# Whole block numbers in TensorE's list, three slots for weighed rows, and tile-wise elu in a graph network

## The chip, the cores and the metric

The kernel runs on one core of a Trainium2 chip. The metric is the device time in microseconds (us) of one execution. The engines are called PE (TensorE), VectorE (DVE in rows), ScalarE (ACT), POOL (GpSimd) and SP (SyncE).

## The reference, cut to what matters

Four residual graph layers run one after the other over 3125 nodes with 128 columns and 100,000 edges sorted by target node. The first three (two plain convolutions, a convolution with eight relations, a gated mean) are cut here; the last is an attention network of three layers (`W1`, `W2` with 8 heads of 64 columns, `W3` with one head of 128):

```python
def _gat_layer(x, src, dst, W, a_src, a_dst, b, heads, concat):
    h = (x @ W).reshape(n, heads, -1)
    al_src = jnp.sum(h * a_src[None], axis=-1)
    al_dst = jnp.sum(h * a_dst[None], axis=-1)
    e = jax.nn.leaky_relu(al_src[src] + al_dst[dst], NEG_SLOPE)
    emax = jax.ops.segment_max(e, dst, num_segments=n)
    ex = jnp.exp(e - emax[dst])
    den = jax.ops.segment_sum(ex, dst, num_segments=n)
    alpha = ex / (den[dst] + 1e-16)
    out = jax.ops.segment_sum(h[src] * alpha[:, :, None], dst, num_segments=n)
    out = out.reshape(n, -1) if concat else out.mean(axis=1)
    return out + b
...
h = jax.nn.elu(_gat_layer(x, src, dst, W1, a_src1, a_dst1, b1, HEADS, True))
h = jax.nn.elu(_gat_layer(h, src, dst, W2, a_src2, a_dst2, b2, HEADS, True))
out = _gat_layer(h, src, dst, W3, a_src3, a_dst3, b3, 1, False)
```

## The kernel before, in words

The nodes lie in 25 blocks (the code says windows; arrays hold 26) of 128 nodes. The edges lie in tiles of 128; a tile that reaches into a second block is visited twice, 808 visits in all, and four visits are a batch, 202 batches. A "pass" goes over all batches once; there are three that gather: the norm pass (relations) and two att8 passes (attention layers 1 and 2, rows of 528 columns: 512 of features, 16 of attention terms).

A pass is written out by hand as one stream per engine, with semaphores between them. Each stream runs 4 batches, then a loop of 33 turns over 6 batches, then a tail for the last two sums (`loop_turns`, L380 to L388; the loop is L385). In a batch:

- SP loads the target numbers of the tiles. POOL gathers the source rows, one indirect transfer a visit (L653), into 12 slots.
- VectorE turns the targets into one-hot columns (L1651). PE multiplies them with the block's per-node values (`look_up`, matmul L1082): that looks a value of the target node up for each edge. VectorE joins the three parts of the looked-up values (`join_look_up`, L1656).
- VectorE builds the one-hot rows that sum edges into nodes (L1682 in attention; L1675 with the weight in the norm pass) and multiplies the gathered rows with their weights (`weigh_rows`, L1687 to L1694) into one of two slots of `rows_w`; it first waits until the sums of two batches ago are done.
- PE sums the weighed rows of the batch two ago into a bank of PSUM for the block (`sum_row`, matmul L1100, two halves of 260 columns a row). In rows 0 and 2 of a batch it waits until the block's bank is free (L1092). ScalarE copies finished banks out.

PE has to know each visit's block. A list `step_pack` in SBUF holds one number per batch, packed in the setup on VectorE: for the batch itself and for the batch two ago the first block as 5 bits and three steps of one bit. PE loads one number a batch into a register and takes it apart (`windows_of`, L390 to L401, the load is L392):

```python
for at_bit in (0, BATCH_BITS):
    found.append((packed >> at_bit) & (2 ** PASS_BITS - 1) if at_bit else packed & (2 ** PASS_BITS - 1))
    for k in range(BATCH - 1):
        found.append(found[-1] + ((packed >> (at_bit + PASS_BITS + k)) & 1))
```

`visit` (L1104) then does, row by row, a sum of the batch two ago and a look-up of this one.

After each att8 pass VectorE divides by the denominators (product L1182), adds the bias and works out elu over the whole array of 26 x 512 columns (L1733 to L1746), eight blocks at a time with ScalarE's exponential (L859) in between. Only then does the next dense stage begin (h2 after the first attention pass, h3 after the second): a loop over 26 tiles in which VectorE copies a tile to one of two staging slots (L1717), PE transposes it (L1134), ScalarE copies the transposes (L829), PE multiplies (L1147) and ScalarE copies the product out (L835 to L847).

## Time and profile before

| | us |
|---|---|
| runs | 5505.32, 5517.63, 5524.84 (median 5517.63) |
| the profiled execution, its whole time | 5494.53 |
| its span, first to last instruction | 5492.7 |

The stages of the span, cut at times read from the timeline, with the busy time of PE and VectorE and the clock granted to PE (1.00 is 2.4 GHz):

| stage | us | PE busy | VectorE busy | PEclk |
|---|---|---|---|---|
| setup of lists and matrices | 872.0 | 505.1 | 784.2 | 0.96 |
| two convolutions | 315.0 | 295.9 | 74.4 | 0.97 |
| dense rel and self | 77.0 | 70.5 | 12.2 | 0.92 |
| norm pass | 1049.0 | 620.0 | 432.8 | 0.50 |
| layer norm, mean, dense h1 | 318.0 | 223.1 | 131.8 | 0.83 |
| first att8 pass | 1089.0 | 866.8 | 823.0 | 1.00 |
| denominators, bias, elu | 69.0 | 0.0 | 55.3 | 0.53 |
| dense h2 | 107.0 | 106.0 | 10.8 | 0.98 |
| preparation | 28.0 | 2.0 | 13.7 | 0.54 |
| second att8 pass | 1092.0 | 869.6 | 824.2 | 1.00 |
| denominators, bias, elu | 69.0 | 0.1 | 55.4 | 0.51 |
| dense h3 | 38.0 | 37.2 | 10.8 | 0.94 |
| third attention layer | 369.7 | 295.8 | 320.6 | 0.94 |

The table shows where the span goes, not what sets each stage's length: a busy share of 0.8 can be an engine that waits, or one whose instructions arrive late.

### The profile page before, as it was taken

The numbers are of one execution on the slowest core, as the hardware profiler recorded it, in microseconds if no ns is written. First come the engines' busy times: TensorE is split into PE (matmuls) and PEld (weight loads), VectorE is DVE, ScalarE is ACT, GpSimd is POOL, SyncE is SP. The second block draws the span as 40 slices with busy tenths as digits, with TensorE's granted clock in tenths as the row PEclk, the third lists the DMA queues.
The fourth block names the chain that finished last, engine by engine and source line by source line (L and its number), as shares of the span: only waits on it lengthen the run. The fifth ranks groups of instructions, "written<-read, shape, count | busy, mean of one in ns | idle before, by whom it ended". The sixth has DMA issues, their size and how long they took to land.

```text
span 5492.7 us, 100786 instructions
## 1 busy us (share of the span) xinstructions
PE 3892.0 (71%) x18840; PEld 2782.4 (51%) x18841; DVE 3549.0 (65%) x9152; ACT 937.1 (17%) x2494; POOL 2466.8 (45%) x2488
## 2 busy tenths in 40 slices
PE   6555557995555556587777777774777777774788
PEld 3321115864444444375555555554555555553688
DVE  8959995213444444434777777774477777777698
ACT  8702452021000000014000000002100000001554
POOL 0000000005777777500666666660376666672343
PEclk9979999995555555598999999997899999997899
DMA  2001236752332222262777777770577777773233
GB/s 59 2 2 49 91 115 247 283 202 82 77 77 76 76 77 76 57 263 97 223 223 224 224 223 224 224 219 23 160 227 224 224 223 224 224 224 93 93 136 109
DMA packets 329862, 820.44 MB, mean 149 GB/s; under 512 B 67152, under 2 KB 186912, under 8 KB 316961
## 3 DMA queue, kind: packets, MB, share of 16 engines
q0 software_dynamic: 155136, 489.97, 30.2%
q1 hardware_dynamic: 174625, 329.21, 17.9%
q8 instruction: 53, 0.87, 0.1%
q14 instruction: 48, 0.39, 0.0%
HBM read 748.34 MB, written 70.61 MB: 149 GB/s over the span
## 4 chain that ended last, share of the span: by engine, by line
PE 46%; DVE 29%; issue 14%; ACT 5%; DMA 2%; DVEq 2%; POOL 1%; ACTq 0%; SPq 0%; POOLq 0%
PE banks L1100 29%; PE banks L976 7%; DVE arena L1694 7%; DVE looked_up_values L1656 3%; PE banks L954 3%; PE banks L1147 3%; DVE arena L1393 2%; DVE arena L1182 2%; DVE arena L1608 1%; DVE factor L1687 1%; DVE arena L1611 1%; DVE arena L1675 1%; DVE x_cur L1439 1%; ACT arena L700 1%; DVE arena L1690 1%
## 5 line engine op out<-in xcount | busy, mean ns | idle before, releaser
L1100 PE MATMUL banks<-arena 128*128 128x260 f32 (+1 forms) x8080 | 2331.2, 424 | 874.2 <-issue 477.8
L1100 PEld LDWEIGHTS banks<-arena 128*128 128x128 f32 x8080 | 1506.1, 214 | 1494.8 <-issue 1288.2
L653 POOL DMA_INDIRECT arena<-att_table,visit_src x1616 | 1527.7, 945 | 676.7 <-issue 377.3
L653 POOL DMA_INDIRECT arena<-rel_table,visit_rel_row x808 | 768.2, 951 | 1526.2 <-DVEq L1639 1258.5
L1694 DVE TENSOR_TENSOR arena<-arena,banks 128x1024 f32<-128x1024 f32 x808 | 949.8, 1217 | 42.2
L809 ACT ACTIVATE arena<-banks 128x260 f32 (+3 forms) x125 | 40.2, 363 | 3168.7 <-PE banks L1100 3168.7
L1682 DVE TENSOR_TENSOR arena<-banks,visit_dst 128x512 f32<-128x512 f32 x404 | 279.3, 691 | 435.4 <-PE banks L1100 435.3
L1656 DVE TENSOR_REDUCE looked_up_values<-banks 128x64 f32<-128x192 f32 (+1 forms) x606 | 192.2, 317 | 534.2 <-PE banks L1082 534.2
L1082 PE MATMUL banks<-parts,arena 128*128 x2424 | 485.0, 200 | 53.9 <-DVE arena L1651 49.3
L954 PE MATMUL banks<-arena 128*128 128x400 f16 x1184 | 276.8, 342 | 204.0 <-DVE arena L1393 115.5
L1082 PEld LDWEIGHTS banks<-parts,arena 128*128 128x128 bf16 x2424 | 271.6, 112 | 104.7 <-issue 57.7
L1393 DVE TENSOR_SCALAR arena<-iota_c,za 128x400 f16<-128x400 f16 x1184 | 323.6, 313 | 0.0
L954 PEld LDWEIGHTS banks<-arena 128*128 128x128 f16 x1184 | 68.9, 98 | 411.9 <-issue 411.5
L1675 DVE TENSOR_SCALAR arena<-iota_col,visit_dst,coef 128x128 f32<-128x128 f32 x808 | 235.1, 362 | 39.3 <-DVE coef L1669 39.0
L1390 DVE TENSOR_TENSOR arena<-iota,za 128x256 f16<-128x256 f16 x592 | 244.8, 414 | 0.2 <-DVE banks L1382 0.2
L616 POOL TENSOR_TENSOR arena<-uf,arena 128x3200 f32<-128x3200 f32 x25 | 153.5, 6142 | 174.0 <-DMA arena<-target_rows 174.0
L871 PE MATMUL banks<-arena 128*128 128x200 f16 x792 | 163.4, 360 | 86.1 <-ACT arena L705 84.6
L1651 DVE TENSOR_SCALAR arena<-arena,iota_part 128x512 bf16<-128x512 f16 x606 | 214.1, 353 | 10.2 <-DMA arena<-visit_rows 10.2
L1054 PE MATMUL banks<-arena,ones 128*128 128x128 f32 x1250 | 151.1, 283 | 59.4 <-DVE arena L1611 59.4
L742 ACT ACTIVATE arena<-arena,uf 128x128 f32<-128x128 f32 x625 | 185.1, 387 | 18.0 <-DMA arena<-target_rows 14.4
L1054 PEld LDWEIGHTS banks<-arena,ones 128*128 128x128 f32 x1250 | 146.7, 198 | 64.6 <-DVE arena L1611 37.6
L1222 DVE TENSOR_SCALAR arena<-iota_deg,arena 128x200 f16<-128x200 f16 x792 | 177.0, 265 | 0.1
(283 smaller groups left out, 3911.9 us busy)
## 6 DMA issues: line engine op xcount, KB each, us to landing
arena<-c_matrix SPq DMA_DIRECT2D x36, 3200.0 KB, 10.5
arena<-visit_rows SPq DMA_DIRECT2D x606, 128.0 KB, 3.3
arena<-c_matrix SPq DMA_DIRECT2D x28, 1600.0 KB, 6.8
c_matrix<-arena SPq DMA_DIRECT2D x200, 200.0 KB, 1.9
arena<-att_table,visit_src POOLq DMA_INDIRECT x1616, 3.9
rel_table<-arena SPq DMA_DIRECT2D x26, 512.0 KB, 2.7
att_table<-arena SPq DMA_DIRECT2D x52, 256.0 KB, 2.0
arena<-rel_table,visit_rel_row POOLq DMA_INDIRECT x808, 2.5
```

The source lines that it names most:

```text
L653: pool.indirect_dma_start(rows_g[:, n % ROW_SLOTS, 0:cols], None, table, bass.IndirectOffsetOnAxis(ap=index[:, n:n + 1], axis=0)).then_inc ...
L954: last = pe.matmul(banks[:, bass.ds(bank, 1), 0:C_COLS], lo_hot[:, k, b, :], key_hot[:, k, b, :], start=False, stop=True, skip_group_check ...
L976: last = pe.matmul(banks[:, g % 2, 0:n * P], rows_of[:, h, 0:D], counts[:, 0:n * CW_BLOCK, h, :], start=(h == 0), stop=(what == "mean" and ...
L1054: last = pe.matmul(into, pe_rows, weights[:, :, h, :], start=(h == 0), stop=(j >= LOOP_W and h == WINDOWS - 1))
L1082: last = pe.matmul(banks[:, 4 + s, k * n_values:(k + 1) * n_values], onehot_t[:, s, k * P:(k + 1) * P], values[:, bass.ds(found[k], 1), 0: ...
L1100: last = pe.matmul(flat_banks[:, bass.ds(bank + 512 * x, cols)], onehot[:, s, k, :], row, start=False, stop=True, skip_group_check=True)
L1390: dve.tensor_tensor(lo_hot[:, k, :, :], iota_16[:, :].unsqueeze(1).to_broadcast([P, CB, P]), c_lo[:, bass.ds(n, 1), :].rearrange("p v b -> ...
L1393: last = dve.tensor_scalar(key_hot[:, k, b, :], iota_c[:, :], c_key[:, bass.ds(n, 1), b:b + 1].rearrange("p v b -> p (v b)"), None, ALU.is ...
L1656: dve.tensor_reduce(looked_up[:, :, 0:n_values], banks[:, 4 + s, 0:BATCH * 3 * n_values].rearrange("p (b c v) -> p b v c", b=BATCH, c=3), ...
L1675: dve.tensor_scalar(onehot[:, s, k, :], iota_col[:, :], visit_dst[:, bass.ds(b * BATCH + k, 1)], coef[:, k:k + 1], ALU.is_equal, ALU.mult) ...
L1682: dve.tensor_tensor(onehot[:, s, :, :], iota_ps.unsqueeze(1).to_broadcast([P, BATCH, P]), of_batch(visit_dst, b).unsqueeze(2).to_broadcast ...
L1694: dve.tensor_tensor(rows_w[:, s, k:k + AT_ONCE, 0:HC].rearrange("p b (h c) -> p b h c", h=HEADS), rows_g[:, r * BATCH + k:r * BATCH + k + ...
```

## The change

The list now holds the four block numbers of one batch whole, five bits each; the packing in the setup becomes one copy and three multiply-adds. `windows_of` goes. PE loads a batch's number (`load_list`) one batch ahead, after row 1 of the batch before (`AHEAD_ROW = 1`), keeps it for the sums two batches later, and takes one block number (`window_of`) or the one bit that picks the bank (`bank_of`) out where it is used. At the head of each turn of the loop it loads three numbers: of the two batches before and of the first one.

`rows_w` and `onehot` get three slots, chosen by the batch's number modulo three, and VectorE waits for the sums of the batch three ago instead of two. Some setup arrays move into the arena to make room, which grows from 26400 to 28912 columns.

The product with the reciprocal denominators, the bias and elu leave the end of the att8 passes (maximum and reciprocal of the denominators stay). In h2 and h3 VectorE now does them per tile: `shape` (product, bias, minimum with 0) writes into the staging slot, ScalarE takes the exponential (`raise_low`), and `bend` (subtract 1, maximum) closes the tile, one tile behind `shape`. Three semaphores are new.

```diff
-BATCH_BITS = PASS_BITS + BATCH - 1
+BATCH_BITS = PASS_BITS * BATCH
...
+    if what in ("h2", "h3"):
+        out.update({"shaped": 2 * W, "low_made": W, "low_raised": W})
...
-        rows_w = arena[:, 19856:24016].rearrange("p (s b c) -> p s b c", s=2, b=BATCH)
-        onehot = arena[:, 24016:25040].rearrange("p (s b c) -> p s b c", s=2, b=BATCH)
+        rows_w = arena[:, 19856:26096].rearrange("p (s b c) -> p s b c", s=3, b=BATCH)
+        onehot = arena[:, 26096:27632].rearrange("p (s b c) -> p s b c", s=3, b=BATCH)
...
+        low_rows = g_flat[:, 0:2 * HC].rearrange("p (s c) -> p s c", s=2)
...
-        def windows_of(eng, b):
-            packed = eng.value_load(step_pack[0:1, b:b + 1] if isinstance(b, int) else step_pack[0:1, bass.ds(b, 1)],
-                                    min_val=0, max_val=2 ** (2 * BATCH_BITS) - 1)
-            found = []
-            for at_bit in (0, BATCH_BITS):
-                found.append((packed >> at_bit) & (2 ** PASS_BITS - 1) if at_bit else packed & (2 ** PASS_BITS - 1))
-                for k in range(BATCH - 1):
-                    found.append(found[-1] + ((packed >> (at_bit + PASS_BITS + k)) & 1))
-            windows = [nc.s_assert_within(eng.snap(w), 0, WINDOWS - 1, skip_runtime_bounds_check_because="the packed list holds windows only")
-                       for w in found]
-            return windows[:BATCH], windows[BATCH:]
...
-            if what == "att8":
-                return [(setup_rows[:, 0:n * HC], ACT.Exp, 1.0) for n in elu_parts()]
...
+                    def raise_low(w, s):
+                        act.wait_ge(sem("low_made"), before(phase, "low_made") + w + 1)
+                        act.activation(low_rows[:, s, :], low_rows[:, s, :], ACT.Exp).then_inc(sem("low_raised"), 1)
                     def tile(w, s, turn, last):
+                        if what in ("h2", "h3") and (not isinstance(w, int) or w + 2 < W):
+                            raise_low(w + 2, s)
                         if not last:
                             copy_tile(w + 1, 1 - s)
                         copy_product(w, s, turn)
...
+                    def first_tiles():
+                        if what in ("h2", "h3"):
+                            raise_low(0, 0)
+                            raise_low(1, 1)
+                        copy_tile(0, 0)
+                    loop_tiles(act, first_tiles, tile)
...
+                    def load_list(b):
+                        return pe.value_load(step_pack[0:1, b:b + 1] if isinstance(b, int) else step_pack[0:1, bass.ds(b, 1)],
+                                             min_val=0, max_val=2 ** BATCH_BITS - 1)
+                    def window_of(packed, k):
+                        found = (packed >> (PASS_BITS * k)) & (2 ** PASS_BITS - 1) if k else packed & (2 ** PASS_BITS - 1)
+                        return nc.s_assert_within(pe.snap(found), 0, WINDOWS - 1, skip_runtime_bounds_check_because="the packed list holds windows only")
+                    def bank_of(packed, k):
+                        found = (packed << (10 - PASS_BITS * k)) & 1024 if PASS_BITS * k <= 10 else (packed >> (PASS_BITS * k - 10)) & 1024
+                        return nc.s_assert_within(pe.snap(found), 0, 1024, skip_runtime_bounds_check_because="one bit")
...
+                    def sum_row(b, r, turn, k, bank):
-                        bank = nc.s_assert_within(pe.snap((found[k] & 1) << 10), 0, 1024, skip_runtime_bounds_check_because="one bit")
-                        if k % 2 == 0:
-                            pe.wait_ge(sem("sums_free"), found[k + 1] + (at["sums_free"] + 1))
-                            pe.sem_inc(sem("sum_begun"), 1)
...
-                            last = pe.matmul(flat_banks[:, bass.ds(bank + 512 * x, cols)], onehot[:, s, k, :], row,
+                            last = pe.matmul(flat_banks[:, bass.ds(bank + 512 * x, cols)], onehot[:, r, k, :], row,
...
+                    def visit(b, s, r, turn, two_ago, this, ahead):
+                        following = None
                         for k in range(BATCH):
-                            sum_row(b - 2, s, (r - 2) % 3, turn - (r < 2), two_ago, k)
-                            if not LOOK_UPS_FIRST:
-                                look_up(b, s, this, (k,))
-                    def last_sums(b, s, r, turn):
-                        for x in range(2):
-                            two_ago, _ = windows_of(pe, b + x)
-                            for k in range(BATCH):
-                                sum_row(b - 2 + x, (s + x) % 2, (b - 2 + x) % 3, (b - 2 + x) // 3, two_ago, k)
-                    loop_turns(pe, visit, last_sums)
+                            if two_ago is not None:
+                                if k % 2 == 0:
+                                    pe.wait_ge(sem("sums_free"), window_of(two_ago, k + 1) + (at["sums_free"] + 1))
+                                    pe.sem_inc(sem("sum_begun"), 1)
+                                sum_row(b - 2, (r - 2) % 3, turn - (r < 2), k, bank_of(two_ago, k))
+                            if this is not None:
+                                look_up(b, s, k, window_of(this, k))
+                            if ahead is not None and k == AHEAD_ROW:
+                                following = load_list(ahead)
+                        return following
+                    lists = [None, None, load_list(0)]
+                    for b in range(4):
+                        lists.append(visit(b, b % 2, b % 3, b // 3, lists[b], lists[b + 2], b + 1 if b < 3 else None))
+                    with pe.Fori(0, (NB - 4) // 6) as i:
+                        lists = [load_list(i * 6 + 2 + k) for k in range(3)]
+                        for k in range(6):
+                            lists.append(visit(i * 6 + 4 + k, k % 2, (k + 4) % 3, i * 2 + (k + 4) // 3, lists[k], lists[k + 2], i * 6 + 5 + k if k < 5 else None))
+                    for b in (NB, NB + 1):
+                        visit(b, b % 2, b % 3, b // 3, load_list(b - 2), None, None)
...
-            packed, of_one, step_of = group_f[:, 0:NB + 2], visit_dst[:, 0:NB], visit_type[:, 0:NB]
-            step(dve.tensor_copy(of_one, by_batch[:, 0:NB, 0]))
-            for k in range(BATCH - 1):
-                tt(step_of, by_batch[:, 0:NB, k + 1], by_batch[:, 0:NB, k], ALU.subtract)
-                step(dve.scalar_tensor_tensor(out=of_one, in0=step_of, scalar=float(2 ** (PASS_BITS + k)), in1=of_one, op0=ALU.mult, op1=ALU.add))
-            step(dve.memset(packed[:, 0:2], 0.0))
-            step(dve.tensor_copy(packed[:, 2:NB + 2], of_one))
-            step(dve.scalar_tensor_tensor(out=packed[:, 0:NB], in0=of_one, scalar=float(2 ** BATCH_BITS), in1=packed[:, 0:NB], op0=ALU.mult, op1=ALU.add))
+            packed = group_f[:, 0:NB]
+            step(dve.tensor_copy(packed, by_batch[:, 0:NB, 0]))
+            for k in range(1, BATCH):
+                step(dve.scalar_tensor_tensor(out=packed, in0=by_batch[:, 0:NB, k], scalar=float(2 ** (PASS_BITS * k)), in1=packed, op0=ALU.mult, op1=ALU.add))
...
                     def weigh_rows(b, s, r, turn):
-                        if later(b, 2):
-                            dve.wait_ge(sem("sum_ready"), at["sum_ready"] + b * BATCH - BATCH)
-                        dve.tensor_tensor(onehot[:, s, :, :], iota_ps.unsqueeze(1).to_broadcast([P, BATCH, P]),
+                        if later(b, 3):
+                            dve.wait_ge(sem("sum_ready"), at["sum_ready"] + b * BATCH - 2 * BATCH)
+                        dve.tensor_tensor(onehot[:, r, :, :], iota_ps.unsqueeze(1).to_broadcast([P, BATCH, P]),
                                           of_batch(visit_dst, b).unsqueeze(2).to_broadcast([P, BATCH, P]), ALU.is_equal)
...
+                    def shape(w, s):
+                        if later(w, 2):
+                            dve.wait_ge(sem("tile_transposed"), at["tile_transposed"] + w - 1)
+                        tile = tile_in[:, s:s + 1, 0:HC]
+                        dve.tensor_tensor(tile.rearrange("p w (h c) -> p w h c", h=HEADS),
+                                          wide[:, bass.ds(w, 1), 0:HC].rearrange("p w (h c) -> p w h c", h=HEADS),
+                                          wide[:, bass.ds(w, 1), HC:HC + HEADS].unsqueeze(3).to_broadcast([P, 1, HEADS, HID]), ALU.mult
+                                          ).then_inc(sem("shaped"), 1)
+                        dve.wait_ge(sem("shaped"), w * 2 + (at["shaped"] + 1))
+                        dve.tensor_tensor(tile, tile, bias_wide[:, att - 1, :].unsqueeze(1), ALU.add).then_inc(sem("shaped"), 1)
+                        dve.wait_ge(sem("shaped"), w * 2 + (at["shaped"] + 2))
+                        dve.tensor_scalar(low_rows[:, s:s + 1, :], tile, 0.0, None, ALU.min).then_inc(sem("low_made"), 1)
+                    def bend(w, s):
+                        dve.wait_ge(sem("low_raised"), at["low_raised"] + w + 1)
+                        tile = tile_in[:, s:s + 1, 0:HC]
+                        dve.scalar_tensor_tensor(out=tile, in0=low_rows[:, s:s + 1, :], scalar=-1.0, in1=tile, op0=ALU.add, op1=ALU.max
+                                                 ).then_inc(sem("tile_staged"), 1)
+                    def stage_bent(w, s, turn, last):
+                        shape(w, s)
+                        if later(w, 1):
+                            bend(w - 1, 1 - s)
+                        if last:
+                            bend(w, s)
+                    loop_tiles(dve, lambda: None, stage_bent if what in ("h2", "h3") else stage)
...
-                    heads = wide[:, :, 0:HC].rearrange("p w (h c) -> p w h c", h=HEADS)
-                    tt(heads, heads, den.unsqueeze(3).to_broadcast([P, W, HEADS, HID]), ALU.mult)
-                    tt(wide[:, :, 0:HC], wide[:, :, 0:HC], over_windows(bias_wide[:, att - 1, :]), ALU.add)
-                    w = 0
-                    for n in elu_parts():
-                        part = wide[:, w:w + n, 0:HC]
-                        low = setup_rows[:, 0:n * HC].rearrange("p (w c) -> p w c", w=n)
-                        step(dve.tensor_scalar(low, part, 0.0, None, ALU.min))
-                        ask()
-                        step(dve.scalar_tensor_tensor(out=part, in0=low, scalar=-1.0, in1=part, op0=ALU.add, op1=ALU.max))
-                        w += n
```

## Rows read from the trace of the kernel before

**Rows 1.** Costliest groups of the page: busy and mean ns, idle before and releaser.

```profile
L1100 PE MATMUL banks<-arena 128*128 128x260 f32 (+1 forms) x8080 | 2331.2, 424 | 874.2 <-issue 477.8
...
L1682 DVE TENSOR_TENSOR arena<-banks,visit_dst 128x512 f32<-128x512 f32 x404 | 279.3, 691 | 435.4 <-PE banks L1100 435.3
...
L1082 PE MATMUL banks<-parts,arena 128*128 x2424 | 485.0, 200 | 53.9 <-DVE arena L1651 49.3
```

**Rows 2.** Instructions of line 385: ns min/median/max, first and last start in us.

```profile
L385 PEldq COMPARE_BRANCH  x33: 79/218/218, 1314.8 to 2305.1; - x33
...
L385 PEldq COMPARE_BRANCH  x33: 79/218/218, 2670.0 to 3710.7; - x33
```

**Rows 3.** Sequencer instructions of lines 1092, 1082 and 1100, whole run.

```profile
L1092 PEldq ALU_OP  x3636: 32/36/36, 1273.2 to 5012.3; - x192
L1092 PEldq FUSED_REGOPS  x1818: 40/46/77, 1273.5 to 5012.4; - x182
...
L1082 PEldq ALU_OP  x4848: 36/36/36, 1269.2 to 5006.2; - x194
L1082 PEldq FUSED_REGOPS  x2424: 46/59/65, 1269.4 to 5006.3; - x187
...
L1100 PEldq ALU_OP  x2424: 32/36/36, 1274.0 to 5013.0; - x187
```

**Rows 4.** Sequencer instructions of lines 392 and 1092 from 3103.9 to 3105.08.

```profile
L392 PEldq FUSED_REGOPS  x2: 46/104/161, 3103.9 to 3104.4; - x2
L392 PEldq TENSOR_LOAD <-step_pack x1: 297/297/297, 3104.0 to 3104.0; - x1
...
L1092 PEldq ALU_OP  x3: 32/36/36, 3104.7 to 3104.9; - x3
L1092 PEldq FUSED_REGOPS  x1: 46/46/46, 3105.0 to 3105.0; - x1
```

**Rows 5.** Timeline of POOL: start, duration, instruction, idle before and releaser.

```profile
3300.32 0.94 POOL L653 DMA_INDIRECT arena<-att_table,visit_src  x1 [0.30 <-issue]
...
3303.29 0.94 POOL L653 DMA_INDIRECT arena<-att_table,visit_src  x1 [0.77 <-DVE arena L1694]
```

**Rows 6.** Timeline from the end of the first attention pass to h2's end.

```profile
3725.89 14.03 DVE L1182 TENSOR_TENSOR arena<-arena 128x13312 f32<-128x13312 f32 x1
...
3789.11 1.97 PE L1134 MATMUL banks<-ident,arena 128*128 128x128 f32 x8 [69.56 <-DVE arena L1717]
...
3790.91 4.63 PE L1147 MATMUL banks<-w_h,arena 128*128 128x264 f32 x16
...
3895.88 0.50 DVE L1462 TENSOR_REDUCE peak<-ab 128x8 f32<-128x208 f32 x1 [15.46 <-ACT ab L847]
```

**Rows 7.** Groups by line with shapes apart: busy us, mean ns, idle before.

```profile
L1182 DVE TENSOR_TENSOR arena<-w_h,arena 128x512 f32<-128x512 f32 x10 | 6.9, 692 | 1.6 <-DMA arena<-in_L_gnn_a_dst 1.3
...
L1745 DVE SCALAR_TENSOR_TENSOR arena<-arena 128x1024 f32<-128x1024 f32 x2 | 2.5, 1225 | 2.4 <-ACT arena L859 2.4
...
L859 ACT ACTIVATE arena<-arena 128x1024 f32<-128x1024 f32 x2 | 2.1, 1057 | 10.6 <-DVEq L1178 10.6
...
L1743 DVE TENSOR_SCALAR arena<-arena 128x1024 f32<-128x1024 f32 x2 | 1.4, 694 | 0.1
```

**Rows 8.** Timeline of VectorE through the second denominator stretch and h3.

```profile
5021.71 14.03 DVE L1182 TENSOR_TENSOR arena<-arena 128x13312 f32<-128x13312 f32 x1
...
5101.88 0.43 DVE L1717 COPY arena<-arena 128x512 f32 x1 [0.93 <-PE banks L1134]
...
5122.64 3.62 DVE L1182 TENSOR_TENSOR x_cur<-x_cur,rows 128x3328 f32<-128x3328 f32 x1 [4.46 <-ACT ab L835]
```

**Rows 9.** Waits of PE over the run: us in total, times, longest.

```profile
PE banks L1100 <- issue: 477.8, 666, 1.4
```

**Rows 10.** Timeline of PE where the self stage begins.

```profile
1243.59 0.69 PE L1134 MATMUL banks<-ident,arena 128*128 128x128 f32 x2 [2.95 <-DVE arena L1717]
```

**Rows 11.** That stretch: PE, PEld, DVE, ACT, POOL busy, PEclk, DMA share, GB/s.

```profile
1242.80:1249.60 6.80, 5.86 (x23) 4.75 (x23) 2.14 (x10) 3.76 (x15) 0.00 (x0) 0.50 0.19 77
```

More of the change, by code:

```diff
@@ L672, in functions_after @@
                 return norm
-            if what == "att8":
-                return [(setup_rows[:, 0:n * HC], ACT.Exp, 1.0) for n in elu_parts()]
             return []
-        def elu_parts():
-            most = 8
-            return [min(most, W - w) for w in range(0, W, most)]
         @block.scalar
@@ L1073, in _ @@
                     flat_banks = banks[:, :, :].rearrange("p k c -> p (k c)")
-                    def look_up(b, s, found, rows):
-                        for k in rows:
-                            if k == 0:
-                                if later(b, 2):
-                                    pe.wait_ge(sem("joined"), at["joined"] + b - 1)
-                                pe.wait_ge(sem("onehot_turned"), at["onehot_turned"] + b + 1)
-                            last = pe.matmul(banks[:, 4 + s, k * n_values:(k + 1) * n_values], onehot_t[:, s, k * P:(k + 1) * P],
-                                             values[:, bass.ds(found[k], 1), 0:n_values], start=True, stop=True)
-                            if k == BATCH - 1:
-                                last.then_inc(sem("looked_up"), 1)
@@ L1098, in sum_row @@
                         for x in range(halves):
[L1099 to L1100 removed]
+                            row = rows_g[:, r * BATCH + k, 0:D] if what == "norm" else rows_w[:, r, k, x * HALF:(x + 1) * HALF]
+                            last = pe.matmul(flat_banks[:, bass.ds(bank + 512 * x, cols)], onehot[:, r, k, :], row,
@@ L1689, in weigh_rows @@
                         dve.tensor_tensor(coef_ps, factor[:, :, 0:HEADS], factor[:, :, HEADS:2 * HEADS], ALU.max).then_inc(sem("coef_made"), 1)
-                        dve.tensor_tensor(rows_w[:, s, :, HC:HC + HEADS], factor[:, :, 0:HEADS], factor[:, :, HEADS:2 * HEADS], ALU.max
+                        dve.tensor_tensor(rows_w[:, r, :, HC:HC + HEADS], factor[:, :, 0:HEADS], factor[:, :, HEADS:2 * HEADS], ALU.max
                                           ).then_inc(sem("coef_made"), 1)
```

46 lines of the change are left out of this document (21 added, 25 removed).

## The prediction

> **What bounds the kernel now.** The loops of the three gather passes take 990.3, 1040.7 and 1040.5 us, over half of the span [rows 2] (the third, not shown there, repeats the second); so they come first. In the list of costliest groups the sum matmuls (L1100) are busy 424 ns each, and before them PE idles 874 us, most of it ended by "issue": it waited for nothing that another engine does. VectorE waits 435 us, all of it for those matmuls [rows 1]. So in a pass neither VectorE nor a transfer holds PE; PE's own instruction stream does. The branch that closes PE's loop gives the pace: from the first to the last of 33 it is 32 iterations of six batches, so 30.95 us an iteration in the first pass and 32.52 in the two others [rows 2].
>
> What fills an iteration shows when one line's sequencer instructions are listed. Over the three passes the line that waits for a free bank (L1092, reached in two rows of a batch's four) issues 3636 register operations and 1818 fused ones: 9 per batch with sums (606 of them). A look-up (L1082) issues two and one, a summed row (L1100) one before its matmuls [rows 3]. In one batch the list load (L392) starts its address at 3103.9, and the first operation of L1092 starts at 3104.7. From spacings of this kind I take 0.75 us for a load with what belongs to it. The three ALU operations and the fused one behind it start at 3104.7 to 3105.0: one each 0.1 us, though each is only 32 to 46 ns long [rows 4]. PE's sequencer is thus never idle in a pass, and 0.1 us per register operation is the price that counts. (Trainium skill, Perfetto Trace Analysis, section on sequencer-only instructions: the profiler reports the execution alone, not fetch and decode. These rows agree. Priced by durations instead, the operations would weigh a third, and the two long passes would come out at about no gain; the spacing decides.)
>
> The third view is the timeline of the gathers. A gather that nothing holds takes 0.94 us behind 0.30 us of issue, 1.25 us with rounding; others wait longer in front, as 0.77 us for VectorE to free a slot [rows 5]. 24 gathers need 30.0 us: a floor below all three iterations, 0.95 us under the first pass and 2.5 us under the others.
>
> The last view is the timeline at the end of an attention pass. VectorE starts on the denominators' product at 3725.89, and PE's first product starts at 3790.91; the stage's products are done at 3895.88 [rows 6]. Nearly all of those 65.0 us are VectorE and ScalarE in turns, with PE idle; the second time it is the same.
>
> **The change, part by part.**
>
> *Loads of the list.* Before, six loads an iteration. A list loaded ahead isn't carried over the loop's edge: three loads at its head, then one in each of five batches, eight in all. Two more at 0.75 us: **+1.5 us an iteration**. Loading ahead hides nothing, since the stream runs in order and is the bound.
>
> *Operations.* Before, a batch needs the 9 at L1092. Now a bank's wait needs shift, mask and add, 3 each. But a value that the loop's body has once worked out isn't worked out again: a summed row issues one ALU operation for its bank, although its block number is a chain of shifts and adds, because L1092 had it [rows 3]. Block numbers 1 and 3 of the batch two ago were worked out for its look-ups, two batches earlier. In four batches of six that lies in the same iteration, and each wait costs one add: 9 become 2. In the first two they become 6. The first look-up loses its shift (-1). Taking one bit of the packed word for the bank needs a shift of its own in the first two rows (+2), one in the fourth that is kept too (0), and perhaps one by zero in the third (0 or 1). So -6 or -5 operations in four batches, -2 or -1 in two: 28 or 22 an iteration, **-2.8 or -2.2 us**. The fused operations left get shorter (59 ns at L1082 with a step more, 46 at L1092 without [rows 3]): some 13 ns in nine of a batch, at most -0.4 in all after what is counted. Net: -2.8 - 0.4 + 1.5 = -1.7, or -2.2 - 0.4 + 1.5 = -1.1; I take **-1.4 us**, the middle, because no row tells a shift by zero from none.
>
> *The two attention passes:* 32.52 - 1.4 = 31.1 us, still above the gather floor of 30.0. 33 iterations x 1.4 x 2 = **-92 us**.
>
> *The first pass:* 30.95 - 1.4 = 29.55 falls below the floor, so gathers bind next, at about 30.05. 33 x 0.9 = **-30 us**; the rest of the saving turns into PE's waits for rows.
>
> *Three slots for weighed rows.* VectorE may build its one-hots for batch b as soon as batch b-3 is summed. Its 435 us wait goes, but the next instruction, the joining of the look-ups (L1656), needs look-ups issued in the same visit as the sums it waited for. So the wait moves down by one instruction. **0.** Its cover is PE's stream; were that faster than VectorE's own work, two slots would have cost the 0.69 us of that one-hot a batch (such a step takes 692 ns [rows 7]).
>
> *Packing the list* in the setup: some five fewer small VectorE steps, beside PE's ordering matmuls: 0. Uncovered, under 3.5 us at 0.69 each.
>
> *Denominators, bias, elu by tiles.* The two stretches go. Instead, per tile, VectorE does a product and a sum of 512 (692 ns each), a minimum and a closing max (694 and 1224 ns for 1024 columns, so about 0.42 and 0.69), and ScalarE an exponential (1057 ns for 1024, so about 0.6) [rows 7]. One tile: 0.69 + 0.69 + 0.42 + 0.69 = 2.5 us, and 0.3 of gaps between dependent steps.
>
> In the second product stage (h2) a tile takes PE (3895.88 - 3790.91) / 26 = 4.0 us [rows 6]. Its transposes are at most 1.0 of that (half of the eight at 3789.11 [rows 6]), and VectorE's 2.8 must fit between two tiles' transposes, beside products of 3.0 or more; so the cover is only 0.2 us or more. Were it 0.3 short, 26 tiles would cost 8 us. ScalarE's 0.6 lies beside the closing step. Only the start is longer, because PE transposes tiles 0 and 1 before the first product: shapes of tiles 0 and 1 (1.9 each), closing 0 (0.7), transposes (1.0), shape 2 (1.9), closing 1 (0.7), transposes (1.0) make 9.1 us to the first product instead of 65.0. **-56 us.**
>
> In the third (h3) the closing copy of a tile's staging already stands 0.93 us waiting for the transposes that free its slot [rows 8]. That wait stays in the loop: shape (w+1) writes straight into the slot that the transposes of tile w-1 empty, and closing w-1 came right before. 2.8 + 0.9 = 3.7 us a tile; 25 x 3.7 + 9 of start and end = 101 us, against 5122.64 - 5021.71 = 100.9 now [rows 8]. **0**, with -15 (gaps free, 3.1 us a tile) to +15 (4.3, transposes twice as long).
>
> **Sum:** -92 - 30 - 56 + 0 = -178 us. The profiled execution took 5494.5 us in all, which makes 5316.5; the median of the runs shown is 23.1 us above it, so 5517.6 - 178 = **5340 us**.
>
> **The rivals.**
>
> *Gathers bind everywhere.* If the stream saves more than I count (operations that share a fused instruction, say), all passes end on the gather floor: 33 x (32.52 - 30.05) x 2 = -163, with -30 and -56: **5269 us**. For it: the floor is only 1 us below my figure. Against it: the loads are counted, not guessed. 0.12.
>
> *The clock.* At the loop's head PE now goes without matmuls for up to 1.4 us, the longest idle on issue today [rows 9], plus the 1.5 of two loads: 2.9 us, once per iteration. Outside the passes there is one gap of 2.95 us before a transpose at 1243.59, and over the 6.8 us from there on the granted clock is 0.50, the 1.2 GHz level [rows 10, 11]. If every head does that, 6.8 us pass at half speed. A batch has 8 sum matmuls and 4 look-ups, 8 x 0.424 + 4 x 0.2 = 4.2 us [rows 1], in 5.2 us of stream; so 6.8 us of stream need 5.5 of matmuls and get 3.4. Up to 2.1 us an iteration are lost, less what PE's queue takes up: 33 x 2.1 x 2 = 139. Half of it gives **5409 us**, all of it 5479. (Trainium skill, TensorE: Matmul & The Clock Gate, "Why this matters for your kernels": idle gaps between bursts of matmuls let the clock fall back. By that rule this rival would hold; rows 10 and 11 agree with it once.) 0.20.
>
> *Slower: nothing is reused.* If each shift and mask is issued anew, a batch saves one operation or none, and the two extra loads decide: -0.6 - 0.4 + 1.5 = +0.5 to 0 - 0.4 + 1.5 = +1.1 us an iteration; in 99 iterations +50 to +109; with -56 the time is 5512 to 5571, middle **5541 us**. It is decided at the first two operations of L1092 in the loop's third batch. Against it: the one ALU per summed row [rows 3]. 0.12.
>
> **How the numbers follow.** The forecast has 0.56. Range 5265 to 5450: it takes in the gather floor, the clock's middle case and the bounds of h3 and of the shift by zero, and leaves out the third rival and the end of the second, under 2 in 10. About 0.3% (17 us) is what a measurement of this kernel can tell from no change. Forecast, floor and clock are all faster; of the third rival I give 0.07 to slower, 0.04 to the same and the rest to faster. Faster 0.89, same 0.04, slower 0.07.
>
> **What would show it.** Right: the loop branch of PE at 31.1 us in the attention passes (30.8 to 31.4) and 30.0 to 30.1 in the first; 810 list loads (8 x 33 x 3, and 18 outside the loops) in place of 612; VectorE's wait for L1100 moved to the joining line; no gap between the attention pass and h2; VectorE's steps of h3 about as long as today's stretch and h3 together. Wrong: iterations at 33 us or more (no reuse), or at 30.0 throughout (floor); a granted clock under 0.95 in the attention passes; ScalarE loading tables in h2, which nothing here shows.

## The result and the profile after

The median fell from 5517.9 us (5505.32 to 5524.84, four runs) to **5254.44 us** (5250.88 to 5270.09, four runs): ratio 0.953, interval 0.9505 to 0.9556. That is 263 us, where 178 were forecast, and 11 us under the low end of the range. The sign was right; the size and the bound named for the attention passes were wrong.

Where it went, from the two profiled executions (spans 5492.7 and 5249.1; first and last starts as in the rows named):

| stretch | before | after | forecast | measured |
|---|---|---|---|---|
| loop of the first pass [rows 2] | 990.3 | 962.7 | -30 | -27.6 |
| loop of attention pass 1 [rows 2] | 1040.7 | 961.6 | -46 | -79.1 |
| loop of attention pass 2 | 1040.5 | 962.6 | -46 | -77.9 |
| denominators to the end of h2 [rows 6] | 170.0 | 115.2 | -56 | -54.8 |
| denominators to the end of h3 [rows 8] | 100.9 | 92.3 | 0 | -8.6 |
| from there to the end | 370.1 | 374.7 | 0 | +4.7 |
| the rest | | | 0 | -0.3 |
| span | 5492.7 | 5249.1 | -178 | -243.6 |

The loop's branch of the kernel after, one row a pass (ns min/median/max, first and last start):

```profile
L1125 PEldq COMPARE_BRANCH  x33: 76/208/208, 1313.8 to 2276.5; - x33
...
L1125 PEldq COMPARE_BRANCH  x33: 76/208/208, 2643.2 to 3604.8; - x33
...
L1125 PEldq COMPARE_BRANCH  x33: 76/208/208, 3804.3 to 4766.9; - x33
```

By 32, an iteration takes 30.08, 30.05 and 30.08 us: one value for all three, although the streams of the first pass and of the others differ [rows 2]. The waits of POOL tell why (us in total, times, longest), first after, then the same wait before:

```profile
POOL arena L642 <- issue: 579.2, 1901, 0.3
...
POOL arena L642 <- DVE arena L1698: 86.8, 285, 0.3
...
POOL arena L642 <- PE banks L1103: 71.6, 235, 0.3
```

```profile
POOL arena L653 <- DVE arena L1694: 267.9, 381, 1.0
```

After, no wait of a gather within a pass is longer than the 0.3 us that one has in any case [rows 5]: the gathers run back to back, 24 in 30.0 us. Before, a gather waited up to 1.0 us for VectorE's release. The bytes do not set that price: in the loop of the first pass the kernel after moves 78 GB/s and in those of the attention passes 242, at the same 30.1 us for 24 gathers.

The groups of the page show where PE's and VectorE's idle time went, first after, then the joining line (L1656 there) before:

```profile
L1103 PE MATMUL banks<-arena 128*128 128x260 f32 (+1 forms) x8080 | 2324.6, 433 | 703.3 <-issue 418.7
...
L1660 DVE TENSOR_REDUCE looked_up_values<-banks 128x64 f32<-128x192 f32 (+1 forms) x606 | 195.4, 322 | 753.9 <-PE banks L1090 751.5
...
L1686 DVE TENSOR_TENSOR arena<-banks,visit_dst 128x512 f32<-128x512 f32 x404 | 274.6, 680 | 0.0
```

```profile
L1656 DVE TENSOR_REDUCE looked_up_values<-banks 128x64 f32<-128x192 f32 (+1 forms) x606 | 192.2, 317 | 534.2 <-PE banks L1082 534.2
```

PE idles 171 us less before its sums. VectorE's 435 us before the one-hot [rows 1] are 0 now, and the joining one instruction further down (L1660) waits 751.5 us in place of 534.2. So 217 of the 435 us moved there, half of what was forecast; VectorE needn't wait for the rest, as the three loops are 185 us shorter.

What PE's stream consists of (the lines answer to those of [rows 3]; L1113 is the wait for a free bank, L1103 the sum, L1090 the look-up, L1071 the load):

```profile
L1071 PEldq TENSOR_LOAD <-step_pack x810: 295/302/354, 1263.5 to 4770.1; - x162
...
L1113 PEldq ALU_OP  x2028: 36/36/36, 1274.4 to 4772.3; - x185
...
L1103 PEldq FUSED_REGOPS  x4040: 37/42/46, 1275.3 to 4773.3; - x193
L1103 PEldq ALU_OP  x3636: 32/36/36, 1275.1 to 4773.1; - x192
...
L1090 PEldq ALU_OP  x4242: 32/36/36, 1270.7 to 4766.5; - x193
L1090 PEldq FUSED_REGOPS  x2424: 46/46/57, 1270.8 to 4766.6; - x187
```

810 loads, as counted. The bank's wait fell from 5454 operations to 2028, 20 an iteration ((2028 - 48 outside the loops) / 99) in place of 54; the bank's choice rose from 2424 ALU operations to 3636, 24 to 36 an iteration; look-ups fell from 48 to 42. Together -28 an iteration: the upper of the two counts. The fused operations got shorter by 14 and 13 ns in the median: 59 to 46 at the look-up, 56 to 42 at the sum, whose line before is

```profile
L1100 PEldq FUSED_REGOPS  x4040: 46/56/73, 1274.1 to 5013.2; - x193
```

The timeline of h2, then of h3 (start, duration, instruction):

```profile
3620.53 0.69 DVE L1729 TENSOR_TENSOR arena<-arena 128x512 f32<-128x512 f32 x1
...
3629.62 5.73 PE L1155 MATMUL banks<-w_h,arena 128*128 128x264 f32 x16
...
3735.70 0.50 DVE L1466 TENSOR_REDUCE peak<-ab 128x8 f32<-128x208 f32 x1 [10.26 <-ACT ab L829]
...
4782.03 0.69 DVE L1729 TENSOR_TENSOR arena<-arena 128x512 f32<-128x512 f32 x1
...
4802.32 0.69 DVE L1729 TENSOR_TENSOR arena<-arena 128x512 f32 x1 [0.90 <-PE banks L1142]
4803.05 0.69 DVE L1734 TENSOR_TENSOR arena<-arena,bias_wide 128x512 f32<-128x512 f32 x1
4803.77 0.43 DVE L1736 TENSOR_SCALAR arena<-arena 128x512 f32<-128x512 f32 x1
4804.11 0.68 DVE L1742 SCALAR_TENSOR_TENSOR arena<-arena 128x512 f32<-128x512 f32 x1
4805.84 0.69 DVE L1729 TENSOR_TENSOR arena<-arena 128x512 f32 x1 [1.05 <-PE banks L1142]
```

The first product of h2 starts 9.1 us after the first shape, as worked out. In h3 a tile takes 3.5 us here and 3.4 in the next: VectorE works 2.5 and waits 0.9 to 1.05 for the transposes.

### The profile page after: what moved, and what is told of

The parts are those of the page before. It is cut to its first block, busy times and chain, and to the rows that moved or that the text cites. A ratio compares the mean times of both kernels' runs of the same rounds, so it can differ in the third digit from the quotient of the medians.

```text
span 5249.1 us, 99066 instructions
## 1 busy us (share of the span) xinstructions
PE 3890.6 (74%) x18840; PEld 2830.6 (54%) x18841; DVE 3555.3 (68%) x9282; ACT 943.9 (18%) x2538; POOL 2470.9 (47%) x2488
## 4 chain that ended last, share of the span: by engine, by line
PE 47%; DVE 26%; issue 15%; ACT 5%; DMA 4%; POOL 2%; DVEq 2%; ACTq 1%; SPq 0%; POOLq 0%
PE banks L1103 28%; PE banks L970 8%; DVE arena L1698 6%; PE banks L948 3%; PE banks L1155 2%; DVE looked_up_values L1660 2%; POOL arena L642 2%; DVE arena L1679 2%; DVE arena L1397 2%; DVE arena L1612 2%; DVE arena L1615 1%; DVE x_cur L1443 1%; ACT arena L682 1%; ACT arena L687 1%; DVE factor L1691 1%
## 5 line engine op out<-in xcount | busy, mean ns | idle before, releaser
L1103 PE MATMUL banks<-arena 128*128 128x260 f32 (+1 forms) x8080 | 2324.6, 433 | 703.3 <-issue 418.7
L1103 PEld LDWEIGHTS banks<-arena 128*128 128x128 f32 x8080 | 1546.4, 220 | 1262.2 <-issue 995.8
L1660 DVE TENSOR_REDUCE looked_up_values<-banks 128x64 f32<-128x192 f32 (+1 forms) x606 | 195.4, 322 | 753.9 <-PE banks L1090 751.5
L1090 PE MATMUL banks<-parts,arena 128*128 x2424 | 488.7, 202 | 55.8 <-DVE arena L1655 49.4
L1090 PEld LDWEIGHTS banks<-parts,arena 128*128 128x128 bf16 x2424 | 284.1, 117 | 111.2 <-issue 59.1
```

The lines of the kernel that those rows point to most:

```text
L1090: last = pe.matmul(banks[:, 4 + s, k * n_values:(k + 1) * n_values], onehot_t[:, s, k * P:(k + 1) * P], values[:, bass.ds(window, 1), 0:n_ ...
L1103: last = pe.matmul(flat_banks[:, bass.ds(bank + 512 * x, cols)], onehot[:, r, k, :], row, start=False, stop=True, skip_group_check=True)
L1660: dve.tensor_reduce(looked_up[:, :, 0:n_values], banks[:, 4 + s, 0:BATCH * 3 * n_values].rearrange("p (b c v) -> p b v c", b=BATCH, c=3), ...
```

## The experiments

**Which part did it.** Three kernels keep the list, the list and the slots, or all but the third slot. Whole-array steps as before, in the kernel after (list and slots are left; the rest of the steps and ScalarE's part are cut here):

```diff
-                    loop_tiles(dve, lambda: None, stage_bent if what in ("h2", "h3") else stage)
+                    loop_tiles(dve, lambda: None, stage)
...
                     step(dve.reciprocal(den, den))
+                    heads = wide[:, :, 0:HC].rearrange("p w (h c) -> p w h c", h=HEADS)
+                    tt(heads, heads, den.unsqueeze(3).to_broadcast([P, W, HEADS, HID]), ALU.mult)
...
```

Two slots, chosen by `s` in place of `r` (the list alone has both edits):

```diff
-                        if later(b, 3):
-                            dve.wait_ge(sem("sum_ready"), at["sum_ready"] + b * BATCH - 2 * BATCH)
-                        dve.tensor_tensor(onehot[:, r, :, :], iota_ps.unsqueeze(1).to_broadcast([P, BATCH, P]),
+                        if later(b, 2):
+                            dve.wait_ge(sem("sum_ready"), at["sum_ready"] + b * BATCH - BATCH)
+                        dve.tensor_tensor(onehot[:, s, :, :], iota_ps.unsqueeze(1).to_broadcast([P, BATCH, P]),
...
```

Expected of the list alone:

> The kernel after with two slots for weighed rows and the denominators, bias and elu over the whole array as before: of the change only the list is left. Theory A (PE's instruction stream got 2.4 us an iteration shorter and the gathers now set the pace of all three passes): iterations of 30.1 us in all passes, some 185 us less than the kernel before, about 5335 us (5320 to 5350). Theory B (the third slot took part in it, because VectorE's 435 us wait for the sums was a real delay of the gathers' slots): iterations stay over 30.8 us in the attention passes, 5385 us or more.

Expected of list and slots:

> The kernel after with the denominators, bias and elu over the whole array as before: list and three slots are left. Theory A: the same as the list alone, within 8 us, about 5335 us; the tile-wise elu is then worth 5335 - 5254 = some 70 to 85 us. Theory B: 5320 us or so, but at least 40 us below the list alone.

Expected of two slots:

> The kernel after with two slots for weighed rows. Theory A: the slots are worth nothing, 5254 us (5244 to 5264), the 435 us wait is back at the one-hot line. Theory B: 5300 us or more, with iterations over 30.8 us in the attention passes.

Measured: list alone 5338.5 us (ratio 0.9689, 0.9659 to 0.9719), list and slots 5325.2 (0.9672, 0.9651 to 0.9693), two slots 5272.1 (0.9572, 0.9553 to 0.9591; its other parts as after). The branch of the first attention pass in the three, in this order:

```profile
L1131 PEldq COMPARE_BRANCH  x33: 76/208/208, 2643.4 to 3610.5; - x33
```

```profile
L1131 PEldq COMPARE_BRANCH  x33: 76/208/208, 2642.0 to 3602.7; - x33
```

```profile
L1125 PEldq COMPARE_BRANCH  x33: 76/208/208, 2642.8 to 3608.5; - x33
```

The list alone brings 30.22 us an iteration here, 73.6 of the 79.1 us that this loop gained; it is nearly all of the gain in the passes, and theory B falls. But the slots aren't worth nothing, as theory A had it: two slots took more than its 5244 to 5264 us. The loop is 6.4 us shorter with three slots beside whole-array elu, and 4.1 us beside tile-wise elu (961.6 after, 965.7 here); in the second attention pass it is 9.9 and 3.2 us. The kernel after differs from its second execution by up to 1.9 us in such a loop. The waits of the kernel with two slots show how:

```profile
DVE arena L1686 <- PE banks L1103: 272.3, 273, 3.7
...
POOL arena L642 <- DVE arena L1698: 69.6, 220, 0.8
```

VectorE's wait at the one-hot is back, its weighing is later at times, and now a gather is held up to 0.8 us, with gathers the bound. These holds are a part only: all waits of gathers within the passes make 740.2 us here and 737.6 after, 2.6 of the 7.3 us by which the two attention loops are longer, and no view here shows the rest. The median's 18 us over the kernel after come from two sets of runs whose intervals touch (0.9572 and 0.953); in the profiled executions most of the difference lies behind h3, where the last stage varies by nearly as much in the same kernel (below).

Tile-wise elu by itself: the kernel with list and slots has its denominators to the end of h2 from 3618.83 to 3789.66, 170.8 us, where the kernel after takes 115.2. In the ratios the step is 0.9672 to 0.953, some 78 us, in the 70 to 85 expected. List and slots came out 13 us under the list alone, where within 8 were expected; the intervals of the two ratios overlap, but the two attention loops alone make 16 us between the profiled executions.

**Which bound stands at 30 us.** Five kernels take away the gathers, the stream's load, both, or add to the stream. Half the gathers, in the kernel before and in the kernel after:

```diff
+                    if n % 2 and n >= ROW_SLOTS:
+                        continue
                     pool.indirect_dma_start(rows_g[:, n % ROW_SLOTS, 0:cols], None, table,
```

The waits of PE and VectorE for the gathers left out go as well (not shown).

List loads without the range check, in the kernel after (the kernel with both has this and the edit above):

```diff
-                        return pe.value_load(step_pack[0:1, b:b + 1] if isinstance(b, int) else step_pack[0:1, bass.ds(b, 1)],
-                                             min_val=0, max_val=2 ** BATCH_BITS - 1)
+                        return pe.value_load(step_pack[0:1, b:b + 1] if isinstance(b, int) else step_pack[0:1, bass.ds(b, 1)])
```

Three loads more an iteration, in the kernel after:

```diff
+                            if not isinstance(b, int) and k == 3 and s == 0:
+                                load_list(b)
                             if ahead is not None and k == AHEAD_ROW:
```

Expected of half the gathers, in the kernel before:

> The kernel before; after the first twelve gathers of a pass every second gather is left out, and the rows of an earlier tile stay in its slot. Theory A (PE's stream sets the pace before): nothing changes, 30.95 us an iteration in the first pass and 32.52 in the two others. Rival (the gathers' slots or the transfers hold something too): an iteration falls by 0.5 us or more.

Expected of half the gathers, in the kernel after:

> The kernel after with every second gather left out in the same way. Theory A: the floor of 30.05 us goes and what is left is PE's stream, 28.4 us an iteration in the first pass and 29.9 to 30.0 in the two others, so the gathers bind by a hair in the attention passes. Rival 1 (the stream alone binds in all passes): 30.1 everywhere. Rival 2 (the stream is far below the gathers in the attention passes): under 29.5 there.

Expected without the range check:

> The kernel after, whose list loads go without the range check: per load one fused operation and one check fewer, 0.29 us by their spacing, 2.3 us an iteration. Theory A (gathers bind): the time stays, 5254 us (5244 to 5264), iterations of 30.05 us. Rival (the stream binds): 27.8 us an iteration in the attention passes, 5254 - 66 x 2.3 = 5100 us.

Expected with more loads:

> The kernel after with three more list loads an iteration, whose numbers nobody uses. Theory A: 0.75 us each on the stream, which the gathers cover by 0.1 us in the attention passes and by 1.6 us in the first: iterations of 32.2 us and 30.6 us, 5254 + 66 x 2.1 + 33 x 0.6 = 5413 us. Rival (a load ahead hides behind matmuls): 5254 us.

Expected of half the gathers without the range check:

> The kernel after with both edits: every second gather left out, and list loads without the range check. Each alone left the attention passes at 30.0 us an iteration. Theory A (two bounds stand at the same place, the gathers at 30.0 and PE's stream at 30.0): with both down an iteration falls to the stream's 27.7 us there and to 26.1 us in the first pass. Rival (a third thing sets 30.0 us, VectorE's weighing for one): it stays at 29.5 or more in the attention passes.

Measured, the branch in the first pass and the first attention pass; half the gathers before:

```profile
L385 PEldq COMPARE_BRANCH  x33: 79/218/218, 1315.5 to 2305.7; - x33
...
L385 PEldq COMPARE_BRANCH  x33: 79/218/218, 2673.0 to 3713.7; - x33
```

Half the gathers after:

```profile
L1127 PEldq COMPARE_BRANCH  x33: 76/208/208, 1311.5 to 2222.4; - x33
...
L1127 PEldq COMPARE_BRANCH  x33: 76/208/208, 2583.4 to 3544.1; - x33
```

Without the range check:

```profile
L1124 PEldq COMPARE_BRANCH  x33: 76/208/208, 1313.3 to 2276.3; - x33
...
L1124 PEldq COMPARE_BRANCH  x33: 76/208/208, 2641.4 to 3602.0; - x33
```

Both:

```profile
L1126 PEldq COMPARE_BRANCH  x33: 76/208/208, 1310.4 to 2148.2; - x33
...
L1126 PEldq COMPARE_BRANCH  x33: 76/208/208, 2507.8 to 3399.8; - x33
```

More loads:

```profile
L1127 PEldq COMPARE_BRANCH  x33: 76/208/208, 1315.4 to 2291.2; - x33
...
L1127 PEldq COMPARE_BRANCH  x33: 76/208/208, 2654.2 to 3680.9; - x33
```

| us an iteration | before | half the gathers before | after | half after | no check | both | more loads |
|---|---|---|---|---|---|---|---|
| first pass | 30.95 | 30.94 | 30.08 | 28.47 | 30.09 | 26.18 | 30.49 |
| attention pass 1 | 32.52 | 32.52 | 30.05 | 30.02 | 30.02 | 27.88 | 32.09 |

Each kernel with half the gathers has one execution: 5503.6 us before, 5184.1 after, 4993.8 with both edits.

Before, PE's stream alone sets the pace: half the gathers change nothing, so no gather had a part in it, and the list alone, with a shorter stream and the same two slots, is faster. (Trainium skill, Perfetto Trace Analysis, section on sequencer-only instructions: the profiler shows the execution without fetch and decode; that the stream binds although its operations are 32 to 60 ns long agrees: an ALU operation of 36 ns holds it 0.097 us from start to start.) After, the first pass stands on the gathers (28.47 with half of them). In the attention passes neither edit alone moves anything, and both together give 27.88: two bounds stand at the same place, stream 30.02 and gathers 30.0. The edit of the check also takes PE's low clock away (last section); it isn't the clock that makes 30.02 out of 27.88, for with half the gathers the 20 turns of this loop in which the clock falls take 30.03 us and the 12 others 30.02. Without the pair, each single run would have been read as "the other one binds". The kernel without the range check took 5248.8 us (0.9536, 0.9516 to 0.9555), the time of the kernel after within the interval; with more loads it took 5392.1 (0.9803, 0.9785 to 0.9821), 21 us less than forecast. Three loads cost 2.07 us in the attention pass over 30.02, 0.69 each in place of 0.75, and the loops so make 11 of the 21 us. The loads do not hide.

**The wait in h3.** Only the closing step writes the staging slot, product and bias go back into the big array:

```diff
-                        if later(w, 2):
-                            dve.wait_ge(sem("tile_transposed"), at["tile_transposed"] + w - 1)
-                        tile = tile_in[:, s:s + 1, 0:HC]
+                        tile = wide[:, bass.ds(w, 1), 0:HC]
...
-                        tile = tile_in[:, s:s + 1, 0:HC]
-                        dve.scalar_tensor_tensor(out=tile, in0=low_rows[:, s:s + 1, :], scalar=-1.0, in1=tile, op0=ALU.add, op1=ALU.max
+                        if later(w, 2):
+                            dve.wait_ge(sem("tile_transposed"), at["tile_transposed"] + w - 1)
+                        dve.scalar_tensor_tensor(out=tile_in[:, s:s + 1, 0:HC], in0=low_rows[:, s:s + 1, :], scalar=-1.0, in1=wide[:, bass.ds(w, 1), 0:HC], op0=ALU.add, op1=ALU.max
```

> The kernel after, in which a tile's product and bias are written back to the big array and only the closing step writes the staging slot, so that no tile waits for the transposes of the tile before. Theory A (in h3 VectorE's work plus its wait for the transposes is a tile's 3.45 us): a tile falls to 2.6 or 2.7 us, h3 loses 26 x 0.8 = 20 us and h2's start 1.4 us: about 5232 us. Rival: ScalarE's exponential and PE stand in the chain as well, a tile stays at 3.4 us, 5254 us.

Measured 5239.5 us (0.9513, 0.9493 to 0.9534). Its timeline of VectorE in h3:

```profile
4787.80 0.68 DVE L1727 TENSOR_TENSOR arena<-arena  x1
4788.52 0.69 DVE L1731 TENSOR_TENSOR arena<-arena,bias_wide 128x512 f32 x1
4789.24 0.43 DVE L1733 TENSOR_SCALAR arena<-arena 128x512 f32 x1
4789.59 0.68 DVE L1741 SCALAR_TENSOR_TENSOR arena<-arena 128x512 f32<-128x512 f32 x1
4790.19 0.69 DVE L1727 TENSOR_TENSOR arena<-arena  x1
```

A tile takes 2.39 us with no wait, less than the 2.6 expected: the wait for the transposes was nearly all of the difference, and ScalarE's exponential is covered. The stretch from the first shape to the end of h3 fell from 92.3 to 65.9 us; the profiled execution has 13.7 us back in the last stage, 384.8 us against 371.1, which varies in the same way without the edit (next). The whole time alone does not prove the gain: the intervals of this ratio and of 0.953 overlap.

**The two kernels side by side, and the best one.** The last kernel joins the in-place edit and the loads without the range check.

> The kernel after, unchanged, beside the next one on the same chip: 5254 us (5248 to 5272 for single runs), the difference of single runs in the last stage, where POOL waits for the loads of target_rows.

> The kernel after with the tile's product and bias in place and list loads without the range check. Theory A: h2 and h3 lose 30 us as in the run with the first alone (27.6 and 2.8 in its profile); the gathers keep the passes at 30.0 us an iteration, and PE's spare 2.3 us take out the small stalls there: 5225 us, 28 us below the kernel after on the same chip. Rival (what h3 gave came back in the stages behind it): 5240 us or more.

Measured on the same chip: after 5258.2 us (0.9545, 0.9531 to 0.9558), the joined kernel **5234.8 us** (0.9498, 0.9485 to 0.9511), 23.4 us faster, where 28 were expected. Its attention loops keep the gathers' 30.0 us. The kernel after, run again, also shows where two executions of one kernel differ: from the reduction that opens the last layer to the end, the span of 5249.1 us has 371.1 us, that of 5260.1 has 384.4. First the run shown above, then the second:

```profile
4878.04 0.20 DVE L1466 TENSOR_REDUCE peak<-ab 128x1 f32<-128x26 f32 x1
...
POOL arena L605 <- DMA arena<-target_rows: 178.1, 23, 11.9
```

```profile
4875.66 0.20 DVE L1466 TENSOR_REDUCE peak<-ab 128x1 f32<-128x26 f32 x1
...
POOL arena L605 <- DMA arena<-target_rows: 190.8, 23, 10.6
```

All of the 11 us between the two executions lies there (13.3 us), nearly all of it in POOL's waits for the transfers of target_rows (12.7). In the kernel before that wait was 174.0 us, in the joined one 195.7.

## Why the prediction was wrong, step by step

- **PE's stream sets the pace before, by the spacing and not the duration.** Right: half the gathers left it at 32.52.
- **Net saving of 1.4 us an iteration, and attention passes at 31.1 us.** This is the step that failed, by size. In the two runs with half the gathers, where the stream binds, an iteration of the attention pass fell by 2.50 us (32.52 to 30.02) and one of the first pass by 2.48 (30.94 to 28.47). The traces of these two runs give the terms: the time from the start of each sequencer instruction of PE to the start of the next, added up by kind over the first attention pass, in us an iteration:

| part of the stream | before | after | measured | forecast |
|---|---|---|---|---|
| list loads with address, check and assert: 6, then 8 | 4.50 | 5.96 | +1.45 | +1.5 |
| operations of bank wait, bank choice and look-up (ALU, and fused ones that go): 126, then 98 | 12.64 | 9.60 | -3.03 | -2.8 or -2.2 |
| the 72 fused operations that stay at sum and look-up | 9.86 | 9.07 | -0.78 | -0.4 |
| all else | 5.53 | 5.39 | -0.13 | 0 |
| iteration | 32.52 | 30.02 | -2.50 | -1.4 |

The loads were right. The count of operations was the upper one, 28, so no shift by zero was issued; 18 of those removed were fused ones at 0.11 us each, so the 28 weigh 3.0 us and not 2.8, while I had taken 2.5, the middle of two counts. The fused operations that stay gave back twice the 0.4 that I called the most: I had taken most of that as counted already among the removed ones. My own extremes (-1.7 to -1.1) didn't hold it, because one price stood for two kinds of operation and the bound on the fused ones was too low.
- **The rival "gathers bind everywhere"** came true, at the 5269 us that it gave, 15 us over the median, and for the reason that it gave: the stream saved more than I counted. I gave it 0.12 and wrote that the floor was only 1 us below my figure; with each kind of operation at its own spacing it would have been the likeliest case. That the stream in the attention passes came down to just the gathers' 30.0 us, and not below, is luck.
- **The first pass, -30.** Right by mechanism and size (-27.6): gathers at 30.08.
- **Three slots, 0.** The wait moved to the joining, half of it; the other half went with the shorter loops. The price was off: with the stream down to the gathers, two slots cost 3 to 10 us an attention loop. My condition for that ("were the stream faster than VectorE's own work") left the gathers out: their release comes late at times, which is shown for a part of the cost alone.
- **h2, -56.** Right (-54.8): 9.1 us to the first product.
- **h3, 0 with -15 to +15.** Measured -8.6: the wait for the transposes stayed as said, VectorE's work was 2.5 and not 2.8 us a tile.
- **The offset of 23.1 us** between the profiled execution and the median was carried over. After, it is 3.6, which makes 20 of the 86 us between forecast and result. The last stage varies by some 13 us from one execution to the next in the same kernel; that this made the 23 us of the runs before is likely, not shown, since those runs left no trace.
- **The clock.** The gap at the loop's head came (2.4 us), the clock fell in 20 of 32 turns of the first attention pass, to 0.96 in its mean, and it cost nothing (below). The rival's step that failed is that PE's lag would be passed on: the stream is 30.02 us with the low clock in it.
- **Nothing reused.** 20 operations an iteration at L1113, not 54 or more: values are reused.

## What to carry to other kernels

When an engine's instruction stream is the bound, price the kinds of operation apart, removed and remaining ones, by their spacing, and put bounds on each term; the next bound a few per cent below can be reached by an error of 1 us. Before a second version is tried, take both candidate bounds away, singly and together: where two stand at the same place, each single edit shows nothing. An in-place intermediate that leaves only the last step to write a shared slot takes a whole round trip out of a short pipeline, here 1.06 us a tile.

## What the runs showed that was not expected

In the kernel after, PE goes without matmuls for 2.38 to 2.53 us at the head of every turn of the first attention loop, and in 20 of 32 turns its granted clock then falls for some 4 us, without any price in the passes. The timeline of PE at one such head, and the stretches around it (PE, PEld, DVE, ACT, POOL busy, PEclk, DMA share, GB/s):

```profile
2916.90 2.10 PE L1103 MATMUL banks<-arena 128*128 128x260 f32 x4 [2.38 <-issue]
...
2920.55 1.12 PE L1103 MATMUL banks<-arena 128*128 128x260 f32 x4
...
2924.86 1.14 PE L1103 MATMUL banks<-arena 128*128 128x260 f32 x4 [0.20 <-issue]
```

```profile
2914.00:2916.00 2.00, 0.52 (x4) 0.19 (x2) 1.42 (x6) 0.00 (x0) 1.42 (x2) 1.00 0.75 232
2916.00:2918.00 2.00, 1.10 (x3) 0.92 (x4) 1.90 (x4) 0.00 (x0) 1.42 (x2) 0.72 0.83 229
2918.00:2920.00 2.00, 2.00 (x7) 1.43 (x6) 1.68 (x3) 0.00 (x0) 1.67 (x2) 0.50 0.85 267
2920.00:2922.00 2.00, 2.00 (x11) 1.54 (x10) 0.00 (x0) 0.00 (x0) 1.39 (x3) 0.93 0.78 204
```

In the gap the clock still reads 1.00; once matmuls start again it is 0.50, the 1.2 GHz level, four of them take 2.10 us where four take 1.12 at the high one, and by 2922 it is back. Before, the attention passes ran at 1.00 throughout. The backlog is worked off some 8 us after the gap: at 2924.86 PE waits for issue again. The loop's turn stays at 30.0 us, so the stream wasn't held: with half the gathers, where the stream binds, turns with the low clock take 30.03 us and turns without it 30.02. That PE's queue takes up the lag is the reading that fits, but the queue itself is in no row. (Trainium skill, TensorE: Matmul & The Clock Gate, "Why this matters for your kernels": an idle gap lets the clock fall. The rows agree in 20 turns of 32; in these passes the fall costs nothing.)

Without the range check the head is shorter: PE's gap there is 1.74 to 1.77 us, and the clock never falls. The whole first attention loop, first after, then without the check:

```profile
2643.20:3604.80 961.60, 824.62 (x3841) 618.44 (x3840) 786.18 (x1537) 32.19 (x95) 727.31 (x768) 0.96 0.83 242
2641.40:3602.00 960.60, 824.68 (x3841) 596.97 (x3840) 783.30 (x1537) 32.41 (x96) 726.59 (x769) 1.00 0.82 242
```

The full clock brings 1 us in 961: the falls had no price to give back.
